# Attention output stored unturned, divided and scaled in the experts' steps instead of in the attention

## The edit

Attention no longer turns and divides its output. ScalarE's copy goes to one of two SBUF tiles, from which five DMAs a group store 4x16 rows of numerators and 4 rows of denominators, each row 1024 positions. Written-out experts' steps become 15 instead of 9. In steps 5 to 12 SyncE loads a piece of numerators (128 x 1024) and the denominators, each row repeated over the 16 partitions of its head (128 x 1024); one step later VectorE takes the reciprocal of all 128 x 1024 and multiplies. The ending has no turning and no copy by ScalarE; its Wout products read the tile as it lies. ScalarE waits for the end of the routing ahead of its first exponential, since the routing's workspace now shares memory with its output tile.

```diff
-COPY_AT, TURN_AT, NORMAL_AT = (39, 47), (47, 49), (47, 49)
+COPY_AT = (39, 47)
...
             def store(g):
-                pair, rows_of = g % 4 * 2, slice(g // 4 * S, g // 4 * S + S)
-                sp.wait_ge(o_done, 2 * g + 2)
-                sp.dma_start(o_d[rows_of, pair * 2 * HD:pair * 2 * HD + GH * HD].rearrange("(n p) d -> p n d", p=P), osb[g % 3]).then_inc(o_out[g % 3], 16)
+                b, at = g // 4, g % 4 * GH
+                sp.wait_ge(o_copied, 2 * g + 2)
+                for h in range(GH):
+                    sp.dma_start(o_d[b, (at + h) * HD:(at + h + 1) * HD, :], oT[32 * h:32 * h + HD, g % 2]).then_inc(o_out[g % 2], 16)
+                sp.dma_start(den_d[b, at:at + GH, :], oT[HD:P:32, g % 2]).then_inc(o_out[g % 2], 16)
...
             act.wait_ge(scaled, 3)
+            act.wait_ge(routed, LINKS)
...
-                act.activation(oT[:, 512 * half:512 * half + 512], pv[half], ACT.Copy).then_inc(o_copied, 1)
+                if g >= 2:
+                    act.wait_ge(o_out[g % 2], 80 * (g // 2))
+                act.activation(oT[:, g % 2, 512 * half:512 * half + 512], pv[half], ACT.Copy).then_inc(o_copied, 1)
...
-            def normalise(g, half):
-                n, u, blocks = 2 * g + half + 1, g % 3, slice(4 * half, 4 * half + 4)
-                dve.wait_ge(o_turned, n)
-                turned_o = pv[half].rearrange("p (n h d) -> p n h d", n=4, h=GH)
-                dve.reciprocal(den[:, blocks], turned_o[:, :, :, HD]).then_inc(den_done, 1)
-                dve.wait_ge(den_done, n)
...
                 if first and g >= 1:
-                    pe.wait_ge(o_done, 2 * g + c - 1)
+                    pe.wait_ge(o_copied, 2 * g + c - 1)
...
-            def turn_outputs(g, half):
-
-                pe.wait_ge(o_copied, 2 * g + half + 1)
-                for i in range(4):
-                    m = pe.transpose(pv[half][:, i * P:(i + 1) * P], oT[:, (4 * half + i) * P:(4 * half + i + 1) * P], ident_f[:])
-                m.then_inc(o_turned, 1)
...
-        PEELED = 9
+        PEELED = 15
+        SCALED_FROM = 5
...
+                if n.loop is None and 0 <= n.at - SCALED_FROM < 2 * B:
+                    m = n.at - SCALED_FROM
+                    c, at = piece(m)
+                    if m >= 2:
+                        sp.wait_ge(o_scaled, m - 1)
+                    sp.dma_start(oT[:, c, at], o_d[m // 2, c * P:(c + 1) * P, :]).then_inc(o_in[m % 2], 16)
+                    rows_of = den_d[m // 2, c * H // 2:(c + 1) * H // 2, :].rearrange("h (o s) -> h o s", o=1)
+                    sp.dma_start(den[:, m % 2], rows_of.broadcast_to([H // 2, HD, S])).then_inc(o_in[m % 2], 16)
...
+                if n.loop is None and 0 <= n.at - SCALED_FROM - 1 < 2 * B:
+                    m = n.at - SCALED_FROM - 1
+                    c, at = piece(m)
+                    dve.wait_ge(o_in[m % 2], 32 * (m // 2 + 1))
+                    dve.reciprocal(den[:, m % 2], den[:, m % 2]).then_inc(inverted, 1)
+                    dve.wait_ge(inverted, m + 1)
+                    dve.scalar_tensor_tensor(out=oT[:, c, at], in0=oT[:, c, at], scalar=scales[:, 2:3], in1=den[:, m % 2], op0=ALU.mult, op1=ALU.mult).then_inc(o_scaled, 1)
...
             def product(n):
-                pe.wait_ge(oT_done, n + 1)
...
-                        m = pe.matmul(ps_s[n % S_RING][:, j * D:(j + 1) * D], oT[:, n % 2, (2 * j + c) * P:(2 * j + c + 1) * P], wo[:, c, :], start=c == 0, stop=c == 1)
+                        m = pe.matmul(ps_s[n % S_RING][:, j * D:(j + 1) * D], oT[:, c, (2 * n + j) * P:(2 * n + j + 1) * P], wo[:, c, :], start=c == 0, stop=c == 1)
                 m.then_inc(s_done, 1)
-            pe.wait_ge(o_in, 64)
+            pe.wait_ge(o_scaled, 2 * B)
             pe.wait_ge(wo_in, 16)
             for n in range(PAIRS):
-                turn(n)
-                if n >= 1:
-                    product(n - 1)
-            product(PAIRS - 1)
+                product(n)
```

More of the change, by code:

```diff
@@ L499, with attention @@
 PADDED = ROUTED + 6
-def attention(nc, psum, qk_d, v_d, o_d, ident, ident_f, masks, pow2, w_all, xg_d, wts, escale, xhl, logits, rank_f, small, gates,
+LINKS = PADDED + 4
+def attention(nc, psum, qk_d, v_d, o_d, den_d, scales, ident, ident_f, masks, pow2, w_all, xg_d, wts, escale, xhl, logits, rank_f, small, gates,
               slot_of, expert_of, xhl_id):
@@ L523, in attention @@
         max_rows = sb("max_rows", [2 * GH * NB, P], F16)
[L525 to L530, removed]
+        oT = sb("oT", [P, 2, S], F32)
+        work = oT[:].rearrange("p n s -> p (n s)")
         sel = work[:, 0:4 * NT * E].rearrange("p (k t e) -> p k t e", k=4, t=NT)
@@ L554, in attention @@
         rows_in = [sem(f"rows_in{n}") for n in range(3)]
-        o_out = [sem(f"o_out{n}") for n in range(3)]
+        o_out = [sem(f"o_out{n}") for n in range(2)]
         stage_in = [sem(f"stage_in{n}") for n in range(3)]
@@ L560, in attention @@
         whole_max, turned, rows_hi, rows_copied = (sem(n) for n in "whole_max turned rows_hi rows_copied".split())
-        o_copied, o_turned, den_done, o_done = (sem(n) for n in "o_copied o_turned den_done o_done".split())
+        o_copied = sem("o_copied")
         ones_set, routed, ranked, exped, scattered, ids_moved = (sem(n) for n in "ones_set routed ranked exped scattered ids_moved".split())
@@ L568, in attention @@
         bank = [psum[:, n, :] for n in range(8)]
-        scales = sb("scales", [P, 3], F32)
-        score_scale, value_scale = scales[:, 1:2], scales[:, 2:3]
+        score_scale = scales[:, 1:2]
         def row_group(h):
@@ L620, in _ @@
             store(GROUPS - 1)
-            for n in range(3):
-                sp.wait_ge(o_out[n], 16 * ((GROUPS - 1 - n) // 3 + 1))
+            for n in range(2):
+                sp.wait_ge(o_out[n], 80 * GROUPS // 2)
         @block.gpsimd
@@ L886, in route @@
                 link(dve.tensor_copy(expert_of[:], per_block[:, 1]))
+                assert count[0] == LINKS, count
             dve.tensor_scalar(scales[:, 0:1], pow2[:, 0:1], 2.0 ** -8, None, ALU.mult).then_inc(scaled, 1)
@@ L901, in _ @@
                         maxima(*maximum_beside(g, k))
-                    for of, half in due(NORMAL_AT, g, k):
-                        normalise(of, half)
                     if k == NU - LEAD - 1 and g + 1 < GROUPS:
@@ L909, in _ @@
                         largest_sum((4, 14, 32).index(k))
-            for k in range(NU):
-                for of, half in due(NORMAL_AT, GROUPS, k):
-                    normalise(of, half)
         @block.tensor
@@ L1032, in _ @@
                         turn_maxima(g + 1)
-                    for of, half in due(TURN_AT, g, k):
-                        turn_outputs(of, half)
                     for of, chunk in due(CHUNK_AT, g, k):
@@ L1037, in _ @@
             for k in range(NU):
-                for of, half in due(TURN_AT, GROUPS, k):
-                    turn_outputs(of, half)
                 for of, chunk in due(CHUNK_AT, GROUPS, k):
@@ L1062, with experts_and_ending @@
 PAIRS = NT // 2
-Y_RING, S_RING, OUT_RING = 8, 6, 4
-AHEAD = 5
-def experts_and_ending(nc, psum, w_all, escale, expert_of, xg_d, y_d, spare_rows, x, o_d, woutt, out, ident_f, gates):
+Y_RING, S_RING, OUT_RING = 8, 8, 4
+def experts_and_ending(nc, psum, w_all, escale, expert_of, xg_d, y_d, spare_rows, x, o_d, den_d, scales, woutt, out, gates):
     with ExitStack() as ctx:
@@ L1095, in experts_and_ending @@
         ps_y = [bank[n].rearrange("p (r d) -> p r d", r=2) for n in (4, 5)]
-        xs, os_ = sb("xs", [P, NT, D], F32), sb("os", [P, NT, D], F32)
+        xs, oT = sb("xs", [P, NT, D], F32), sb("o_all", [P, 2, T], F32)
+        den = sb("den", [P, 2, S], F32)
         wo = sb("wo", [P, 2, D], F32)
-        oT = xgT[:].rearrange("p u k t -> p (u k t)").bitcast(F32).rearrange("p (u x) -> p u x", u=2)
         spare_w = w_all[:].rearrange("p e h w -> p (e h w)").bitcast(F32)
@@ L1108, in experts_and_ending, with piece @@
         r2 = ring(2 * Y_RING + 8, OUT_RING)
-        ps_t, ps_s = [bank[6], bank[7]], [bank[n] for n in range(S_RING)]
+        ps_s = [bank[(n + 6) % 8] for n in range(S_RING)]
         y_in = [sem(f"y_in{n}") for n in range(Y_RING)]
+        o_in = [sem(f"o_in{n}") for n in range(2)]
         outs = [sem(f"out{n}") for n in range(OUT_RING)]
-        x_in, o_in, wo_in, o_turned, oT_done, s_done, f1_done, f2_done, g_done, r1_done, r2_done = (
-            sem(n) for n in "x_in o_in wo_in o_turned oT_done s_done f1_done f2_done g_done r1_done r2_done".split())
+        x_in, wo_in, inverted, o_scaled, s_done, f1_done, f2_done, g_done, r1_done, r2_done = (
+            sem(n) for n in "x_in wo_in inverted o_scaled s_done f1_done f2_done g_done r1_done r2_done".split())
         block = ctx.enter_context(nc.Block())
-        PEELED = 9
+        PEELED = 15
+        SCALED_FROM = 5
+        def piece(n):
+            return n % 2, slice(n // 2 * S, n // 2 * S + S)
         assert (NBLK - PEELED) % 2 == 0
```

(21 more changed lines are left out.)

## What the kernel has to compute

```python
def reference(x, Wqkv, Wout, gate_w, w1, w2, w3):
    xn = layernorm(x)
    q, k, v = split_heads(xn @ Wqkv.T)               # 16 heads of 16
    q, k = rope(q), rope(k)
    attn = softmax(where(causal, -inf, q @ k.T * 16 ** -0.5))
    s = merge_heads(attn @ v) @ Wout.T
    weights, experts = top_k(softmax(xn @ gate_w.T), 2)
    weights = weights / weights.sum(-1)
    h = silu(xn @ w1[e].T) * (xn @ w3[e].T)          # for the two experts e of a token
    g = silu(sum(weights * (h @ w2[e].T)))
    return x + s * g
```

## The kernel as it stood

| what | value |
|---|---|
| median of 3 runs | 1005.18 us |
| time of the profiled execution | 1007.03 us |
| its span | 1005.0 us |
| TensorE (PE) busy | 859.0 us (85%) |
| VectorE (DVE) busy | 677.2 us (67%) |
| ScalarE (ACT) busy | 656.4 us (65%) |
| DMA | 131.58 MB, mean 131 GB/s |
| first and last turning product of attention (L994) | starts at 224.9 and 630.6 us |
| experts' first product | starts at 638.53 us |
| experts' last down products in the chain of waits | start at 951.34 us |
| one steady experts' step in the chain | 5.24 us of up products, 2.62 us of down products |
| L1265 DVE, 128x512 with two operands and a scalar | mean 751 ns, 78 times |
| L767 DVE, 128x256, the scaled division's product | median 484 ns, 32 times |
| L1267 DVE, 128x512 | mean 692 ns, 78 times |
| L1214 ACT, 128x512 | mean 629 ns, 78 times |
| ending, VectorE: L1284 (two a pair), L1294, L1301 (one each a pair) | mean 481, 688, 691 ns |
| L1274 DVE starts in the first steps | 660.62, 669.81, 678.99, 688.32, 698.36, 708.19 us |

### Profiler output for the unedited kernel

How to read it: one execution, slowest core, us unless ns; L and a number is a source line. 1 busy time by engine, 2 the same in 40 slices (tenths; PEclk the granted TensorE clock), 3 DMA queues, 4 the chain that set the end, 5 groups by cost and what they waited for, 6 DMA issues and landing times. The chain is left out here.

```text
span 1005.0 us, 27010 instructions
## 1 busy us (share of the span) xinstructions
PE 859.0 (85%) x9802; PEld 546.4 (54%) x9803; DVE 677.2 (67%) x1355; ACT 656.4 (65%) x1185; POOL 350.1 (35%) x310
## 2 busy tenths in 40 slices
PE   1788604697899999999999999698999999999994
PEld 0355302243344444344444443587888888888883
DVE  5899909987799999899999950233343333433348
ACT  2699723497799988889899998333344344444465
POOL 1000000657789501799899100022222222222200
PEclk9899855599899999999999998799999999999997
DMA  9266699646843323555665300575423222232186
GB/s 246 97 236 239 250 207 236 226 130 175 204 109 67 66 67 80 106 151 150 146 149 129 66 14 12 108 208 150 115 63 73 63 68 68 63 72 64 48 278 240
DMA packets 220956, 131.58 MB, mean 131 GB/s; under 512 B 166848, under 2 KB 200128, under 8 KB 220864
## 3 DMA queue, kind: packets, MB, share of 16 engines
q1 hardware_dynamic: 201344, 84.63, 34.1%
q0 software_dynamic: 10944, 33.08, 10.0%
q10 hardware_dynamic: 8576, 12.58, 4.4%
HBM read 52.89 MB, written 50.11 MB: 102 GB/s over the span
## 5 line engine op out<-in xcount | busy, mean ns | idle before, releaser
L723 ACT ACTIVATE probs<-psum,scales 128x512 f32<-128x512 f32 (+2 forms) x640 | 368.3, 665 | 58.6 <-PE psum L952 36.9
L736 DVE TENSOR_REDUCE row_max<-psum 128x1 f32<-128x512 f32 (+3 forms) x640 | 369.2, 632 | 52.4 <-PE psum L933 42.5
L929 PE MATMUL psum<-kT,qz 64*128 64x512 f16 (+3 forms) x768 | 222.0, 348 | 50.4 <-DMA vt<-v_d 33.6
L948 PE MATMUL psum<-qz,kT 64*128 64x512 f16 (+3 forms) x768 | 220.0, 334 | 22.6 <-DMA vt<-v_d 10.7
L1320 PE MATMUL psum<-xgT,w_all 128*128 128x256 f16 x1872 | 213.2, 274 | 11.9 <-DMA xgT<-xg_d 7.6
L1320 PEld LDWEIGHTS psum<-xgT,w_all 128*128 x1872 | 183.6, 98 | 35.4 <-issue 13.3
L986 PE MATMUL psum<-probs,vt 128*32 128x256 f32 (+1 forms) x2560 | 195.1, 378 | 1.1 <-ACT probs L723 1.1
L1194 POOL DMA_INDIRECT y_d<-ysb,row_of x78 | 75.0, 961 | 326.7 <-issue 178.6
L948 PEld LDWEIGHTS psum<-qz,kT 64*128 64x128 f16 x768 | 68.6, 94 | 162.1 <-ACT probs L723 100.7
L1265 DVE SCALAR_TENSOR_TENSOR hf<-psum,escale,sil 128x512 f32<-128x512 f32 x78 | 58.6, 751 | 115.9 <-ACT sil L1208 113.9
L1214 ACT ACTIVATE hh<-hf 128x512 f16<-128x512 f32 x78 | 49.1, 629 | 93.5 <-DVE hf L1265 91.6
(11 more groups left out here) (160 smaller groups left out, 1257.6 us busy)
## 6 DMA issues: line engine op xcount, KB each, us to landing
qk_d<-aug SPq DMA_DIRECT2D x32, 512.0 KB, 3.1
w_all<-y_d SPq DMA_DIRECT2D x32, 256.0 KB, 6.0
v_d<-vaug SPq DMA_DIRECT2D x32, 136.0 KB, 2.9
vt<-v_d SPq DMA_DIRECT2D x16, 272.0 KB, 4.2
w_all<-in_x SPq DMA_DIRECT2D x4, 1024.0 KB, 8.3
stage<-in_w1t ACTq DMA_DIRECT2D x8, 512.0 KB, 5.3
stage<-in_w3t ACTq DMA_DIRECT2D x8, 512.0 KB
stage<-in_w2t ACTq DMA_DIRECT2D x8, 512.0 KB, 5.4
```

Of the source, the lines that this page charges most:

```text
L723: act.activation(to, unit_view(SLOT["S", g, k], heads, hi - lo), ACT.Exp, scale=score_scale).then_inc(s_taken, 1)
L736: dve.tensor_reduce(row_max[:, 1 - c, place(heads[0]):place(heads[-1]) + 1, i], view, AX, ALU.max).then_inc(m_taken, 1)
L929: m = pe.matmul(ps[:, n * w:end], qz[b][r, h // 2, i * P:(i + 1) * P], kT[b][r, h // 2, k0:k0 + w], start=True, stop=not masked)
L948: m = pe.matmul(ps[:, at:at + w], kT[b][r, h // 2, j * P:(j + 1) * P], qz[b][r, h // 2, lo:hi], start=True, stop=not masked)
```

## On the chip

Run time went up by 2.9%.

| | kernel before | kernel after |
|---|---|---|
| median of 4 runs | 1006.44 us | 1035.55 us (1031.45 to 1036.98) |
| span of the profiled execution | 1005.0 us | 1035.2 us |
| VectorE busy | 677.2 us | 721.0 us |
| TensorE busy | 859.0 us | 844.9 us |
| first to last exponential of attention | 193.8 to 628.4 us | 196.8 to 624.0 us |

The change made the kernel slower: the ratio is 1.029, 95% interval 1.025 to 1.0329. (Ratios leave disturbed runs out, so one is not always the quotient of two medians.) The two spans differ by 30.2 us, which the last two lines of the table divide up. Attention's first exponential came 3.0 us later, attention itself took 7.4 us less (434.6 and 427.2), the way from there to the experts 0.3 us less, the experts' steps 34.6 us more (315.4 and 350.0), and the ending 0.3 us more (51.1 and 51.4).

The account below looks back on a forecast made before the run. It took TensorE as busiest in attention, with VectorE and ScalarE close behind, and VectorE as setting the eight experts' steps with reciprocals. Sum: 1005 - 13 (attention) - 2 (ending) + 32 (experts) = 1022 us, range 1010 to 1031.

Parts of the forecast that it names:

- The price of the reciprocal: In the experts' steps: VectorE's reciprocal costs by its length, near 5.9 ns a column, an estimated 6.2 us for 1024 columns.
- the rest of VectorE's chain: In an experts' step: VectorE's own work with its waits for ScalarE, put at about 4.9 us.
- The strongest way to the other side: In the experts' steps: long reciprocals run near 1 ns a column, fit VectorE's idle time; kernel near 991 us; faster 0.07.
- The eight steps: In the experts: VectorE sets eight steps of 12.4 us, beyond what two buffers can hide, 32 us more.
- The doubled loads hide behind VectorE then: In the experts' eight steps: the doubled loads of attention's output hide behind VectorE's work; no time of their own in the sum.
- Attention, 0.85 us for each of 15 groups, 13 us: In attention: turning leaves TensorE and division leaves VectorE, ScalarE keeps its work; 0.85 us less a group, 13 us less.
- The ending, 2 us: In the ending: ScalarE loses its copies but VectorE's 2.3 us a pair stays; 2 us less.

## Looking back

### Why the prediction was right in its direction and wrong in its size

The main cause of the slowdown is the reciprocal of 1024 columns on VectorE, eight times 6.55 us, in steps that TensorE had filled before: these eight steps took 63.7 us before the change and 97.2 after it, 12.15 each. With the reciprocals and products kept and the loads left out, the kernel took 1027.36 us; with neither it took 992.18, with steps of 7.86 us. That is 35.2 us by VectorE's work alone. The loads are a second cost: with the reciprocal replaced by a cheap multiplication and the loads kept, the kernel still took 1009.25 us, 17.1 more than with neither and 4.9 more than the kernel before. And with reciprocals of 64 columns (0.55 us each) it took 1028.31 us: in the six of its steps with loads the rows' second write was issued behind the loads, and VectorE waited 6.1 to 7.5 us for it. So the reciprocal sets the steps as the change stands, and the loads hold a second limit close under it, which comes out when the reciprocal is made short.

- **The price of the reciprocal (held).** It was worked out from calls of 8 to 32 columns as 6.2 us, and measured 6.55. The product was put at 1.3 us and took 1.285, the step at 12.4 us and took 12.15. That the step came out this close is in part luck: the reciprocal was put 0.35 us too short, and the rest of VectorE's chain 0.5 us too long (4.9 against 4.4 us, by the chain of waits from 698.14 to 702.59 us). On 8 of the 128 partitions the reciprocal took 6.53 us, on 64 columns 0.55 us: the length of the row is the price. The strongest way to the other side, a long call near 1 ns a column, is out. The Trainium skill, "VectorE: DVE Perf Modes", section "First, the fixed hardware budget", says that the reciprocal is an iterative divide with a repeat count of 8; the trace fits such a repeating divide in that a column costs several times what it costs the product, 6.2 ns against 1.04 ns (the product took 1285 ns for 1024 columns, other products of this form 751 ns for 512). How a count of 8 makes 6 times the product is not shown by any run.
- **The eight steps (held, a little low).** Forecast was 8 x 12.4 - (2 x 10 + 6 x 7.86) = 32 us. The eight steps took 97.2 us after (688.03 to 785.27 us) and 63.7 before (688.32 to 751.98 us, as the steps behind the slow ones ran at 6.7 to 6.9 us and caught up), so 33.6 us.
- **"The doubled loads hide behind VectorE then" (failed).** The sum put nothing for the attention's output being loaded as 8 MB in eight steps instead of 4 MB in four. That holds once the reciprocals run: in these steps the writes are given and land while VectorE is busy. But the loads begin two steps before the work on them reaches its pace. These two steps took 12.3 and 11.3 us (664.42, 676.75 and 688.03 us) against 9.2 and 9.3 before (669.81, 678.99 and 688.32 us), 5.1 us that were not in the sum. VectorE waited there 5.98 and 6.26 us for the rows' write. With the loads left out they took 7.3 and 6.8 us, so the loads are shown to be the cause; that the same 1 MB of loads cost less before, in rows of 1 KB, is not explained by any run. Of the 33.6 and 5.1 us, 3.4 came back behind the last reciprocal, where two steps took 7.0 us on the mean, and the steps ahead had been 0.7 us shorter: by TensorE's products the experts took 34.6 us more.
- **Attention, 0.85 us for each of 15 groups, 13 us (failed, and the largest miss).** The sum took most of the work lifted off TensorE, the busiest engine, 0.85 of 1.1 us, as time lifted off each group. Attention gave 7.4 us, and by the new attention alone, with the old experts and ending, the kernel took 997.28 us against 1004.4, ratio 0.9938 (0.9901 to 0.9976). The busy time left TensorE nearly as forecast, but the group kept its length. By the starts of ScalarE's copies the steady groups took 25.57 us before (312.51, 338.08, 363.65 us) and 25.56 after (311.61, 337.17, 362.73 us). Here is the second of them before and after (length; PE, PEld, DVE, ACT, POOL busy and count; PEclk, DMA share, GB/s):

```profile
338.10:363.60 25.50, 25.20 (x395) 11.63 (x393) 24.67 (x49) 23.65 (x43) 2.96 (x2) 1.00 0.31 66
...
337.20:362.70 25.50, 24.32 (x387) 10.85 (x385) 23.69 (x44) 23.65 (x43) 7.58 (x4) 1.00 0.31 66
```

TensorE lost 0.9 us of work in it and VectorE 1.0, ScalarE none, and nothing became shorter. TensorE's waits for ScalarE's exponentials grew in this group from 0.3 to 1.1 us, and over attention from 7.1 us (225 to 620 us) to 16.6 us (228 to 616 us). ScalarE's own waits for TensorE's scores stayed at 1.1 us in this group. So the period is that of ScalarE's work together with its exchange of scores and exponentials with TensorE; this is argued from these waits, as no run changed ScalarE's work. The gain came at the two ends, 3.9 us in the first two groups and 4.1 us in the last one (26.3 to 22.2 us); the groups between lost 0.6. The 4.1 us of the last group are firm: it took 22.2 or 22.3 us in all seven profiles with the new attention. The rest is not: from first to last exponential these seven took 423.9 to 430.4 us, 4.2 to 10.7 less than the one profile of before, and none came near 13.
- **The ending, 2 us (failed).** ScalarE lost its copies, but a pair took 1.99 us before and after, by VectorE's products at 993.09 and 995.08 us before, 1023.30 and 1025.29 us after. VectorE's four instructions followed one another without a wait in these pairs of both kernels, so ScalarE's time was not in the pair's length. The ending took 0.3 us more.
- **Outside the sum.** The first exponential came 3.0 us later in the profiled execution. The delay is there before the routing's workspace or ScalarE's new wait matters: TensorE's first score product, which waited for its loads, began at 154.51 us against 151.49, and from there to the first exponential it is 42.3 us in both. In the six other kernels with the new attention the first exponential lay between 194.9 and 197.2 us; whether that is the chip or the new layout of memory stays open.

Together the profiled spans give 3.0 - 7.4 - 0.3 + 34.6 + 0.3 = 30.2 us. The forecast had -13 - 2 + 32 = 17. The 13 us between them are 5.6 too much hoped from attention, 2.3 from the ending, 2.6 too little in the experts' steps and 3.0 us of start, less 0.3 on the way to the experts.

How the last group lost 4 us before can be read from the stretches of 5 us around its start (length; PE, PEld, DVE, ACT, POOL busy and count; PEclk, DMA share, GB/s). Before the change:

```profile
601.00:606.00 5.00, 4.46 (x57) 1.93 (x53) 0.74 (x2) 5.00 (x11) 0.00 (x0) 1.00 0.02 5
606.00:611.00 5.00, 3.78 (x27) 1.35 (x27) 0.74 (x2) 3.74 (x8) 0.00 (x0) 0.74 0.20 52
611.00:616.00 5.00, 5.00 (x42) 1.44 (x41) 0.00 (x0) 2.78 (x5) 0.00 (x0) 0.57 0.00 0
```

And after the change:

```profile
601.00:606.00 5.00, 4.68 (x59) 1.84 (x51) 0.00 (x0) 5.00 (x11) 0.00 (x0) 1.00 0.02 3
606.00:611.00 5.00, 4.92 (x69) 1.95 (x61) 0.00 (x0) 5.00 (x11) 0.00 (x0) 1.00 0.34 56
611.00:616.00 5.00, 4.72 (x58) 1.62 (x50) 0.00 (x0) 5.00 (x12) 0.00 (x0) 1.00 0.01 3
```

Before, TensorE's clock was 0.74 and 0.57 of full speed in the last two of them, with ScalarE waiting for it; from 609 to 611 us it was 0.50, the lower of its two levels (1.2 GHz against 2.4). After, it stayed at 1.00. What TensorE did ahead of the fall stands in its own timeline of before: it waited 1.76 us for ScalarE's copy, only to turn it (the second line, in brackets).

```profile
605.26 0.20 PE L952 MATMUL psum<-masks 64*128 64x64 bf16 x2
607.22 0.66 PE L994 MATMUL psum<-ident_f,oT 128*128 128x128 f32 x4 [1.76 <-ACT oT L708]
```

In the kernel with the new attention and the old experts the clock was 1.00 in the same stretches too, and the last group 22.2 us. That the wait brought the clock down, and how much of the 4.1 us is the clock and how much the turning itself, is argued from this order of events and not shown by a run of its own.

### What to carry to other kernels

Work is free on another engine only up to the idle time that this engine has in one step, and a division must be priced by the columns of a row: take reciprocals before a row is repeated, and with the numbers spread over the partitions (the same count of numbers was 6.5 us as 8x1024 and 0.55 us as 128x64; a whole kernel that divides correctly this way was not run). When an engine is 94 to 99% busy but others are near it, find out who waits for whom in one steady period before its saved time is counted: here 0.9 us of 25.6 went from TensorE's work into its waits. Loads put into a step are to be priced by what stands behind them in the queues, here the rows' writes on which the next step waits, and not by their bytes alone: behind 1 MB such a write took 4.8 and 4.6 us in the one form of the loads and 8.0 and 6.9 in the other.

### What the runs showed of the hardware

- VectorE's reciprocal in f32: 546 ns for 64 columns, 6545 ns for 1024, 6532 ns for 1024 on 8 partitions: 6.2 ns for each further column, whatever the partitions.
- An indirect DMA's instruction on GpSimd, which reads its offsets from SBUF, took 2.01 us instead of 0.96 when it began 0.11 us behind the start of a VectorE product with two SBUF inputs (eight times in one kernel), and 0.96 us when it began 0.02 us ahead of one. During the 6.5 us of a reciprocal (one input) it took 0.96 us. The Trainium skill, "SBUF — State Buffer", section "Who interferes with whom", says that a VectorE instruction with two SBUF inputs contends with a GpSimd instruction that reads SBUF, that one with at most one input outside the 2-port modes does not, and that the order of issue decides who blocks. The three durations of the GpSimd instruction agree; the product took 1.28 us in either order, so no run here shows VectorE blocked in its turn.
- This small delay put the second write of a step behind the loads, and went with steps of 12.3 to 13.7 us where the same work took near 9 us, so 1 us on an engine that is 35% busy can matter more than its length. Where no loads were issued it cost the step its own 1.05 us.
- From its issue to its landing the rows' second write took 2.4 us where no loads were issued (median), 3.8 to 5.7 us behind one load of 1 MB in rows of 1 KB, 6.1 to 8.3 us behind two loads of 512 KB in rows of 4 KB, and 4.4 to 5.4 us when it was issued 0.08 us ahead of these two.
